# Routed rows written to a place of their own by token and rank, with page ends and tile table made in the routing stage

### What is the reference?

```python
logits = jnp.dot(x, Wr) + br                       # 32 experts
aff = jax.nn.sigmoid(logits)
top_v, top_i = jax.lax.top_k(aff, 8)               # 8 experts per token
top_w = top_v / (jnp.sum(top_v, axis=-1, keepdims=True) + 1e-09)
w_full = zeros((T, 32)).at[arange(T)[:, None], top_i].set(top_w)
shared = jnp.dot(silu(x @ Wg_s + bg_s) * (x @ Wu_s + bu_s), Wd_s) + bd_s
gate = silu(einsum('th,ehi->eti', x, Wg) + bg[:, None, :])
up = einsum('th,ehi->eti', x, Wu) + bu[:, None, :]
down = einsum('eti,eih->eth', gate * up, Wd) + bd[:, None, :]
routed = einsum('te,eth->th', w_full, down)
...
x = x + gb * (shared + routed)
```

### What was edited?

An expert's result for a token now goes, without accumulation, to a row of its own in one tensor `yk`: row 8 x token + rank, where rank counts the token's chosen experts. The routing stage writes that row number beside the weight for each expert, so a routed row grows from 292 to 320 numbers. The expert stage picks the weight and the row number together. The final stage loads eight rows per token and sums them: VectorE three of the four 128-token parts, GpSimd the fourth in three halving adds. The clearing of the accumulators goes. The padding rows, the tile table and the split of the shared expert's weights move into the routing stage. The diff, cut to its core:

```diff
-TRASH = TOPK * P
+FIRST = TOPK
 PAGE = 2 * BLK
-RW = D + E + 4
-WCOL, IDCOL = D, D + E
+RW = D + 2 * E
+WCOL, TOCOL = D, D + E
 NTILE = 160
-SPARE = TRASH + NTILE * PAGE
+SPARE = FIRST + NTILE * PAGE
...
-            def clear_acc(b):
-
-                for k in range(2):
-                    sp.dma_start(d["acc"][k][bass.ds(b * BLK, BLK)].rearrange("(p a) n -> p (a n)", p=P),
-                                 zero[:, :]).then_inc(acc_zero, 16)
...
+            sp.dma_start(d["sh_raw"][:, :], d["wexp"][E]).then_inc(shared_in, 16)
...
+            sp.wait_ge(padded, 3)
+            for e in range(E):
+                r = sp.value_load(ends[0:1, e:e + 1], min_val=FIRST, max_val=LIMIT)
+                sp.dma_start(d["rows"][bass.ds(r, BLK)].rearrange("(p a) n -> p (a n)", p=P),
+                             pad[:, :, :].rearrange("p a n -> p (a n)")).then_inc(pads_out, 16)
+            sp.dma_start(d["rows"][SPARE:SPARE + BLK].rearrange("(p a) n -> p (a n)", p=P),
+                         pad[:, :, :].rearrange("p a n -> p (a n)")).then_inc(pads_out, 16)
+            sp.wait_ge(tabled, 3)
+            sp.dma_start(d["tiles"].rearrange("(p g) c -> p g c", p=P), table[:, :, :]).then_inc(table_out, 16)
+            sp.dma_start(d["tile_expert"].rearrange("(p g) -> p g", p=P), owner[:, :]).then_inc(table_out, 16)
+            sp.wait_ge(pads_out, 16 * (E + 1))
+            sp.wait_ge(table_out, 32)
...
+            act.wait_ge(shared_in, 16)
+            nc.scalar.activation(d["sh_hi"][:, :], d["sh_raw"][:, 0:WCOLS], ACT.Copy).then_inc(shared_made, 1)
...
+            nc.vector.memset(pad[:, :, :], 0.0).then_inc(padded, 1)
+            dve.wait_ge(padded, 1)
+            nc.vector.tensor_copy(pad[:, :, TOCOL:TOCOL + E], pad_id[:, :].unsqueeze(2).to_broadcast([P, TT, E]))\
+                .then_inc(padded, 1)
+            dve.wait_ge(shared_made, 1)
+            nc.vector.tensor_tensor(d["sh_lo"][:, :], d["sh_raw"][:, 0:WCOLS], d["sh_hi"][:, :].bitcast(F32),
+                                    ALU.subtract).then_inc(shared_made, 1)
...
-                        nc.vector.match_replace(rest[:, t, :], top[:, t, :], aff[:, t, :], 0.0).then_inc(routed, 1)
+                        nc.vector.match_replace(rest[:, t, :], top[:, t, :], aff[:, t, :], -1.0).then_inc(routed, 1)
                     ready(2 + 2 * TT)
-                    nc.vector.tensor_tensor(sel[:, :, :], aff[:, :, :], rest[:, :, :], ALU.subtract)\
+                    dve.wait_ge(placed, at(b * PLACED))
+                    nc.vector.tensor_scalar(msk[:, :, :], rest[:, :, :], 0.0, None, ALU.is_lt).then_inc(placed, 1)
+                    dve.wait_ge(placed, at(b * PLACED + 1))
+                    dve.sem_inc(settled, 1)
+                    nc.vector.tensor_tensor_scan(rank[:, :, :].rearrange("p t e -> p (t e)"), ones[:, :],
+                                                 msk[:, :, :].rearrange("p t e -> p (t e)"), 0.0, ALU.mult, ALU.add)\
+                        .then_inc(placed, 1)
+                    nc.vector.tensor_tensor(sel[:, :, :], aff[:, :, :], msk[:, :, :], ALU.mult)\
                         .then_inc(routed, 1)
                     nc.vector.tensor_reduce(total[:, :], top[:, :, :], mybir.AxisListType.X, ALU.add)\
                         .then_inc(routed, 1)
-                    ready(2 + 2 * TT + 1)
-                    dve.wait_ge(placed, at(b * PLACED))
-                    nc.vector.tensor_scalar(msk[:, :, :], sel[:, :, :], 0.0, None, ALU.is_gt).then_inc(placed, 1)
...
+                    dve.wait_ge(placed, at(b * PLACED + 2))
+                    nc.vector.tensor_tensor(hrow[u][:, :, TOCOL:TOCOL + E], rank[:, :, :],
+                                            idf[:, :].unsqueeze(2).to_broadcast([P, TT, E]),
+                                            ALU.add).then_inc(rowed, 1)
+                    dve.wait_ge(rowed, at(b * ROWED + 4))
+                    nc.vector.tensor_scalar_add(idf[:, :], idf[:, :], float(TOPK * T)).then_inc(rowed, 1)
...
-                    nc.vector.tensor_tensor(idx[u][:, :, :], best[:, :, :],
-                                            trash[:, :].unsqueeze(1).to_broadcast([P, TT, TOPK]),
-                                            ALU.max).then_inc(placed, 1)
+                    nc.vector.tensor_copy(idx[u][:, :, :], best[:, :, :]).then_inc(placed, 1)
...
+            dve.wait_ge(placed, at(B * PLACED))
+            nc.vector.tensor_tensor(ends[:, :], page[:, :], fill[:, :], ALU.add).then_inc(padded, 1)
...
-            sp.dma_start(page_row[:, :], d["page_row"]).then_inc(consts, 16)
-            sp.dma_start(to_spare[:, :], d["to_spare"]).then_inc(consts, 16)
-            sp.dma_start(enum[:, :], d["enum"].partition_broadcast(P)).then_inc(consts, 16)
-            sp.dma_start(pad_id[:, :], d["pad_id"]).then_inc(consts, 16)
-            sp.dma_start(ident[:, :], d["ident"]).then_inc(consts, 16)
-            sp.wait_ge(padded, 3)
-            for e in range(E):
-                r = sp.value_load(ends[0:1, e:e + 1], min_val=TRASH, max_val=LIMIT)
-                sp.dma_start(d["rows"][bass.ds(r, BLK)].rearrange("(p a) n -> p (a n)", p=P),
-                             pad[:, :, :].rearrange("p a n -> p (a n)")).then_inc(pads_out, 16)
-            sp.dma_start(d["rows"][SPARE:SPARE + BLK].rearrange("(p a) n -> p (a n)", p=P),
-                         pad[:, :, :].rearrange("p a n -> p (a n)")).then_inc(pads_out, 16)
-            sp.wait_ge(tabled, 3)
-            sp.dma_start(d["tiles"].rearrange("(p g) c -> p g c", p=P), table[:, :, :]).then_inc(table_out, 16)
-            sp.dma_start(d["tile_expert"].rearrange("(p g) -> p g", p=P), d["owner"][:, :]).then_inc(table_out, 16)
-            sp.wait_ge(table_out, 32)
+                        split, summed, picked, scaled, matched, selected, named, landed, aside], x_in + w_in)
             sp.dma_start(lookup[:, :], d["tiles"].rearrange("t c -> (t c)").unsqueeze(0)).then_inc(table_in, 16)
             sp.dma_start(expert_of[:, :], d["tile_expert"].partition_broadcast(P)).then_inc(table_in, 16)
+            sp.dma_start(enum[:, :], d["enum"].partition_broadcast(P)).then_inc(consts, 16)
+            sp.dma_start(ident[:, :], d["ident"]).then_inc(consts, 16)
             sp.wait_ge(table_in, 32)
...
-                        d["acc"][j % 2], bass.IndirectOffsetOnAxis(ap=ids[j][:, t:t + 1], axis=0),
-                        y[j][:, t, :], None, compute_op=ALU.add).then_inc(added[j % 2], 16)
+                        d["yk"], bass.IndirectOffsetOnAxis(ap=ids[j][:, t:t + 1], axis=0),
+                        y[j][:, t, :], None).then_inc(added[j % 2], 16)
...
-                nc.vector.tensor_tensor(chosen[j][:, :, :], xr[j][:, :, WCOL:WCOL + E],
-                                        mine[j][:, :].unsqueeze(1).to_broadcast([P, TT, E]), ALU.mult)\
+                nc.vector.tensor_tensor(chosen[j][:, :, :, :], xr[j][:, :, WCOL:WCOL + 2 * E]
+                                        .rearrange("p t (k e) -> p t k e", k=2),
+                                        mine[j][:, :].unsqueeze(1).unsqueeze(1).to_broadcast([P, TT, 2, E]), ALU.mult)\
                     .then_inc(selected, 1)
                 dve.wait_ge(selected, at(n + 1))
-                nc.vector.tensor_reduce(weight[j][:, :], chosen[j][:, :, :], mybir.AxisListType.X, ALU.add)\
+                nc.vector.tensor_reduce(weight[j][:, :, :], chosen[j][:, :, :, :], mybir.AxisListType.X, ALU.add)\
                     .then_inc(picked, 1)
 
-            def name(n, j, uses):
-
-                dve.wait_ge(x_in[j], dma_at(uses))
+            def name(n, j, odd):
+
+                dve.wait_ge(picked, at(n + 1))
                 dve.wait_ge(landed, at(n - 3))
-                nc.vector.tensor_copy(ids[j][:, :].unsqueeze(2), xr[j][:, :, IDCOL:IDCOL + 1].bitcast(I32))\
-                    .then_inc(named, 1)
+                if j % 2 == 0:
+                    nc.vector.tensor_copy(ids[j][:, :], weight[j][:, :, 1]).then_inc(named, 1)
+                else:
+                    nc.vector.tensor_scalar(spare[:, :], weight[j][:, :, 1], float(TOPK * B * T), float(BLK),
+                                            ALU.is_ge, ALU.mult).then_inc(aside, 1)
+                    dve.wait_ge(aside, at(odd + 1))
+                    nc.vector.tensor_tensor(ids[j][:, :], weight[j][:, :, 1], spare[:, :], ALU.add).then_inc(named, 1)
...
-                for k in range(2):
-                    sp.dma_start(acc[k][u][:, :, :], d["acc"][k][bass.ds(b * T, T)]
-                                 .rearrange("(t p) n -> p t n", p=P)).then_inc(acc_in[u], 16)
+                sp.dma_start(yk[u][:, :, :], d["yk"][bass.ds(b * (TOPK * T), TOPK * T)]
+                             .rearrange("(t p k) n -> p t (k n)", p=P, k=TOPK)).then_inc(acc_in[u], 16)
...
-                    nc.gpsimd.tensor_tensor(both[u][:, :, :], acc[0][u][:, :, :], acc[1][u][:, :, :],
-                                            ALU.add).then_inc(merged, 1)
```

(146 more changed lines are left out.)

9 lines of the change are left out of this document (removed).

### What did one profiled run look like?

How to read it: one execution, slowest core, us unless ns; L and a number is a source line. 1 busy time by engine, 2 the same in 40 slices (tenths; PEclk the granted TensorE clock), 3 DMA queues, 4 the chain that set the end, 5 groups by cost and what they waited for, 6 DMA issues and landing times. The chain is left out here.

```text
span 5139.2 us, 88265 instructions
## 1 busy us (share of the span) xinstructions
PE 4011.4 (78%) x23281; PEld 2875.3 (56%) x23281; DVE 2497.3 (49%) x6102; ACT 2425.2 (47%) x4369; POOL 2637.6 (51%) x2297
## 2 busy tenths in 40 slices
PE   5776999999999999999997544331577777777745
PEld 4554666565666666666664544331466666666634
DVE  3663444444444444444443554541455555555545
ACT  0333656666566665666664000000455555555511
POOL 0004434343344333443432477775488888888844
PEclk7897989999899998999998555565798989888967
DMA  4798999999999999999998455554898999989966
GB/s 124 239 313 234 276 274 280 277 284 277 276 278 277 279 278 276 282 278 280 279 279 247 166 200 199 202 197 169 246 199 190 196 195 194 196 189 197 196 191 215
DMA packets 906854, 1210.97 MB, mean 236 GB/s; under 512 B 79288, under 2 KB 761689, under 8 KB 906684
## 3 DMA queue, kind: packets, MB, share of 16 engines
q1 hardware_dynamic: 789900, 1049.80, 67.0%
q0 software_dynamic: 116736, 160.51, 16.6%
q10 hardware_dynamic: 176, 0.20, 0.0%
HBM read 623.48 MB, written 586.73 MB: 235 GB/s over the span
## 5 line engine op out<-in xcount | busy, mean ns | idle before, releaser
L858 DVE CUSTOM_DVE_ANT_0 at_scores<-at_bS,at_CS 128x512 f32<-128x512 f32 x1030 | 712.1, 691 | 1220.4 <-PE at_bS L917 1217.9
L1645 POOL DMA_INDIRECT acc<-sx_y,sx_ids x640 | 1035.3, 1618 | 303.4 <-issue 195.9
L814 ACT ACTIVATE at_probs<-at_scores,at_negmax 128x512 f32<-128x512 f32 x1030 | 744.0, 722 | 876.8 <-DVE at_negmax L858 872.6
L787 POOL TENSOR_TENSOR at_tri_val<-at_tri,at_genC 128x384 f32<-128x384 f32 x260 | 216.5, 833 | 1391.0 <-DVE at_genC L847 1390.8
L961 PE MATMUL at_bX<-at_probsT,at_val 128*32 128x256 f32 (+1 forms) x4096 | 651.4, 397 | 4.6 <-ACT at_probsT L822 3.4
L926 PE MATMUL at_bT<-at_ident,at_probs 128*128 128x128 f32 x4112 | 636.2, 279 | 0.0
L822 ACT ACTIVATE at_probsT<-at_bT 128x512 f32<-128x512 f32 x1028 | 598.8, 582 | 0.0
L1188 POOL DMA_INDIRECT rows<-po_hrow,po_idx x512 | 509.6, 995 | 154.4 <-issue 153.5
L1814 PE MATMUL sx_px<-sx_ident,sx_xr 128*128 128x128 f32 x1296 | 226.1, 322 | 412.7 <-DVE sx_xlo L1735 271.6
L917 PE MATMUL at_bS<-at_ident,at_PS 128*128 128x128 f32 x2575 | 521.7, 302 | 0.0
L926 PEld LDWEIGHTS at_bT<-at_ident,at_probs 128*128 128x128 f32 x4112 | 498.0, 144 | 0.4 <-issue 0.4
(11 more groups left out here) (277 smaller groups left out, 7446.0 us busy)
## 6 DMA issues: line engine op xcount, KB each, us to landing
scrC<-at_genC SPq DMA_DIRECT2D x260, 512.0 KB, 4.8
scrP<-at_genP SPq DMA_DIRECT2D x260, 512.0 KB, 5.6
sx_xr<-rows SPq DMA_DIRECT2D x164, 584.0 KB, 5.3
at_CS<-scrC SPq DMA_DIRECT2D x518, 160.0 KB, 3.2
at_PS<-scrP SPq DMA_DIRECT2D x518, 160.0 KB, 3.7
at_CS<-scrC SPq DMA_DIRECT2D x259, 256.0 KB, 3.5
at_PS<-scrP SPq DMA_DIRECT2D x259, 256.0 KB, 4.2
sx_raw<-in_wexp SPq DMA_DIRECT2D x164, 385.0 KB, 6.2
```

Source lines behind the costliest of these rows:

```text
L814: nc.scalar.activation(probs[t % 2][:, :], scores[t % 2][:, :], ACT.Exp, bias=negmax[:, qb:qb + 1], scale=-1.0).then_inc(exped, 1)
L858: nc.vector.tensor_tensor_reduce(out=scores[t % 2][:, :], in0=b_S[t % 2][:, :], in1=CS[n % NB][:, qb, :], scale=-SCALE, scalar=BIG, op0=AL ...
L1645: nc.gpsimd.indirect_dma_start(d["acc"][j % 2], bass.IndirectOffsetOnAxis(ap=ids[j][:, t:t + 1], axis=0), y[j][:, t, :], None, compute_op= ...
```

### What were the times without the change?

| | us |
|---|---|
| median of 3 runs | 5148.38 (5136.89 to 5169.08) |
| profiled execution: its own time | 5141.04 |
| profiled execution: span | 5139.2 |
| last scatter of the routing stage to first row load of the expert stage | about 3568 to 3634 |
| expert stage, its tiles | about 3634 to 4900 |
| final stage | about 4900 to 5139 |

### What was expected?

The prediction took GpSimd's accumulating writes to pace the expert stage, then TensorE, and loads the final stage. Minus 208 (expert), minus 50 (page ends), 0 (routing) and plus 70 (final) summed to minus 188 us: 4960 us, range 4860 to 5060.

### What happened to the run time?

Run time went down by 4.7%.

The kernel after takes 4905.64 us (median of 4 runs, 4899.27 to 4916.58), the kernel before 5147.3 us (median of 4). The ratio is 0.9527, with a 95% interval of 0.9492 to 0.9563: 4.7% faster. The profiled execution took 4899.27 us, its span 4897.1 us.

The account below looks back on a forecast made before the run.

Parts of the forecast that it names:

- GpSimd sets the pace of the expert stage: Expert stage: four accumulating writes of 1618 ns a tile keep GpSimd busy 6.3 of 7.7 us; plain writes need 5.1.
- TensorE is the next limit, at 6.4 us a tile, minus 208 us: Expert stage: TensorE limits next, a tile takes 6.4 us, 1.3 us less, 160 times: minus 208 us.
- TensorE's 5.8 us: Expert stage: TensorE's busy time per tile in the profile before, taken as the limit after the change.
- 0.6 was allowed: Expert stage: waits on other engines, bringing a tile from TensorE's 5.8 us to the expected 6.4 us.
- 5.1 was estimated: Expert stage: GpSimd's four plain writes a tile, each 995 ns and an estimated 0.3 us between two, 5.1 us.
- VectorE's doubled selection: Expert stage: VectorE's selection doubles, an estimated 0.6 us more, and fits within the 6.4 us tile.
- Page ends (the padding rows behind each expert's last row) beside the last scatters, minus 50 us: Between routing and expert stages: page ends are issued while GpSimd still scatters the last batches, minus 50 us.
- The routing stage stays paced by its scatters, 0 us: Routing stage: scatters still set its pace and clearing the accumulators was off the path, so 0 us.
- The final stage takes 18.1 us a batch, set by its loads, and VectorE's reduction fits beneath, plus 70 us: Final stage: 18.1 us a batch against some 14, plus 55 us, and 15 us for the first load: plus 70.
- the 329 read off a stage of smaller loads: Final stage: 329 GB/s, from 217 GB/s at a share of 0.66, prices 6.0 MB a batch at 18.1 us.
- priced at 8.3 us at most: Final stage: VectorE's reduction of 6144 columns, at most 8.3 us by a 690 ns copy of 512, fits beneath loads.
- The old batch: Final stage before the change: some 14 us a batch, from about 235 us for 16 batches.

Follow-up runs that it names:

- the one kernel that was profiled on another chip: The kernel after, with page ends issued only once all routing-stage scatters have landed: 4915.22 us, ratio to the kernel before 0.9585.

### Why was the prediction right, and where two of its terms were off?

The main cause of the 241.7 us: an accumulating indirect write of 128 rows holds GpSimd for 1554 ns, a plain one for 960, and 640 of them, four to a tile, paced the expert stage. With the accumulation alone dropped from the kernel before, it took 4809.88 instead of 5146.42 us, and a tile 5.65 instead of 7.79 us. The expert stage became 329 us shorter in the kernel after. The final stage then gave 127 us back, and with the page ends issued earlier the expert stage began 40 us sooner.

- GpSimd sets the pace of the expert stage and the change lifts that: right. With writes of half the bytes but still accumulating, the instruction kept 1554 ns and the kernel 5137.44 us, although the DMA engines' share fell from 0.91 to 0.74; a tile became 0.15 us shorter. The busy DMA engines were hardly a second limit.
- TensorE is the next limit, at 6.4 us a tile, minus 208 us: the mechanism was right, the size too small. The tile takes 5.74 us and the stage 329 us less. The mis-sized term is TensorE's 5.8 us, read at a granted clock of 0.91 as if it would stay. With the waits for GpSimd gone TensorE is busy for 93% and is granted 1.00 of 2.4 GHz; its work is 5.4 us a tile, and 0.37 us of idle time come on top where 0.6 was allowed. That TensorE and not GpSimd is the limit now is read from the trace alone: GpSimd's writes and the gaps behind them come to 5.4 us as well, where 5.1 was estimated, but VectorE waits for them for only 9.1 of 800 us. No run speeds up one of the two by itself. VectorE's doubled selection did fit, and grew by 0.27 us a tile (292 to 425 ns and 286 to 420 ns) where 0.6 was estimated. The Trainium skill, page "TensorE: Matmul & The Clock Gate", Part 1, says that the clock follows how busy TensorE has been; the rise from 0.90 to 1.00 as its busy share rose from 77 to 93% agrees. The mean share does not settle the clock: with the half-sized accumulating writes TensorE was again busy for 77% and was granted 0.94.
- Page ends (the padding rows behind each expert's last row) beside the last scatters, minus 50 us: right, at 40. Delaying them behind the scatters brought the gap between the last scatter and the expert stage's first row load from 30 back to 68 us. The overlap isn't free: 32 of them take 58 us to issue beside the scatters and 50 alone. Both go through the same DMA engines: from 3508 to 3590 us the queue of the page ends holds them for 68% of the time and that of the scatters for 24%.
- The routing stage stays paced by its scatters, 0 us: right. From first to last scatter it is 677.7 us before and 679.0 after, though 17.8 MB of clearing went and each row grew by 112 bytes.
- The final stage takes 18.1 us a batch, set by its loads, and VectorE's reduction fits beneath, plus 70 us: this step failed, and the stage cost 127 us. Two things were wrong in opposite directions. The transfers need only 16.1 us a batch: with the sum replaced by a copy, the DMA engines moved 370 GB/s at a share of 0.95, which stands for 389 GB/s at a full share and not for the 329 read off a stage of smaller loads. But with VectorE's sum a batch took 20.4 us. The reduction was priced at 8.3 us at most, by a copy of neighbouring numbers, and it takes 10.7 us because its eight numbers lie 1 KB apart; with neighbours it took 6.5 us and the kernel 4868.14 us. And it was compared with the loads alone: VectorE has 7 to 8 us of other work in a batch, 95.95 us in 179 us of the final stage before, and all of it is on the same engine, which is busy for 269.5 of 300 us after. The old batch was sized too long as well: from one batch to the next it was 13.1 us, while 235 us divided by 16, 14.7 us, has the stage's start and end in it. So the batches cost 16 times 7.3 us, 117 us, and start and end 10 where 15 was estimated.

The two misses, 121 us too little gain in the expert stage and 57 us too little loss in the final stage, partly cancel (with 10 us for the page ends they leave 54 us), which is why 4905.64 us lies in the range of 4860 to 5060. That is luck in part: with the expert stage's miss alone the sum would be 4839 us, below the range.

### What carries over to other kernels?

When a stage is paced by GpSimd's indirect writes, count the instructions and look at the shortest and the median duration. Here these were 1550 and 1554 ns; half the bytes left them as they were, and a plain write in place of the accumulating one brought them to 954 and 960. A plain write needs a place of its own for every result, and a later stage that reads and sums them all: here that took back 127 of 329 us. When the pacing engine is relieved, price the next one at the clock that it will have when it is no longer waiting. Before new work is called hidden beneath a transfer, add it to all that its engine does already in that stage, and price a reduction by one that reads with the same stride.

### What did the runs show that was not expected?

- An accumulating indirect write of 128 rows takes GpSimd 1554 ns for rows of 512 B and of 1024 B alike; a plain one takes 960 ns for rows of 1024, 1168 and 1280 B.
- On the DMA engines an accumulating write of 1 KB rows takes about three times as long as a plain one. These are the software queue's lines in windows of the expert stage (packets, MB, share of the 16 engines), of before, over 1100 us and 565 writes:

```profile
q0 software_dynamic: 81151, 73.90, 51.1%
```

  and of after, over 800 us and 557 writes:

```profile
q0 software_dynamic: 26721, 72.99, 23.3%
```

  That is 1.0 us of all 16 engines per write against 0.33 us, for the same bytes, in packets of 0.9 KB on average against 2.7 KB.
- VectorE's reduction of 6144 columns took 10.7 us with the eight numbers of a group 1 KB apart and 6.5 us with them side by side.
- The first scatter of the routing stage started at 2861.9 us in the one kernel that was profiled on another chip, and between 2883.3 and 2901.6 us in the six other profiled runs, though the code ahead of the routing stage is the same in all. What caused either spread was not looked into.
